# A three-stage software pipeline over sequences: the barrier between loop bodies is replaced by two alternating sets of semaphores, and four of 16 scan units pass into the next body

## What was changed

1. Every semaphore exists twice (Phase 0 and Phase 1), and bodies use the two sets in turn. In the middle of a body (the step "turn") each engine drains and reports; the set of the body before is then cleared, and the gate of the next body is raised. An engine begins its next body with a wait on that gate and a drain, and waits for the signals of the body before only where it uses its data or its banks.
2. The last four of 16 scan units (12 to 15) with mamba_y3, the output projection and its layer norm move from SECOND to the head of THIRD, in the next body. The buffers of the mamba stage are not doubled: the new projection waits for the carried units.
3. ORDER is a new interleaving. The loop holds two bodies per turn, so its code is twice as long.

```diff
+CUT = 12
-SECOND = (["mamba_x", "mamba_xi", "mamba_z", "mamba_conv", "mamba_bc", "mamba_dt", "mamba_sp"]
-          + [s for u in range(NU) for s in ([f"mamba_s{u - 2}"] if u > 1 else []) + [f"mamba_m{u}"]
...
-THIRD = (["xattn_c", "xattn_x", "xattn_kv", "xattn_q", "xattn_s0"]
+def units(a, b):
+
+    return [s for u in range(a, b + 2) for s in
+            ([f"mamba_s{u - 2}"] if u - 2 >= a else []) + ([f"mamba_m{u}"] if u < b else [])
+            + ([f"mamba_c{u - 1}"] if a <= u - 1 < b else []) + ([f"mamba_u{u}"] if u < b else [])
+            + ([f"mamba_y{(u - 2) // NP}"] if u - 2 >= a and (u - 2) % NP == NP - 1 else [])]
+
+SECOND = (["mamba_x", "mamba_xi", "mamba_z", "mamba_conv", "mamba_bc", "mamba_dt", "mamba_sp"] + units(0, CUT))
+THIRD = (units(CUT, NU) + ["mamba_out", "mamba_ln", "xattn_c", "xattn_x", "xattn_kv", "xattn_q", "xattn_s0"]
...
 ORDER = """
-    mamba_x attn0_x mamba_xi xattn_x mamba_z xattn_c mamba_conv attn0_q mamba_bc xattn_q mamba_dt mamba_sp attn0_k
...
-    ffn0_m3 mamba_m15 mamba_u14 mamba_u15 mamba_c14 mamba_c15 mamba_s13 ffn0_out mamba_s14 mamba_y3 moe_ln ffn0_ln
-    mamba_s15 mamba_out ffn0_res mamba_ln
+    mamba_m12 mamba_m13 attn0_x mamba_u12 mamba_c12 mamba_u13 attn0_q attn0_k mamba_m14 mamba_c13 mamba_u14
+    mamba_m15 mamba_s12 mamba_u15 attn0_v mamba_s13 mamba_x attn0_s0 attn0_s1 mamba_xi mamba_c14 mamba_c15 mamba_y3
+    attn0_t0 mamba_s14 mamba_s15 attn0_s2 mamba_z mamba_conv mamba_out mamba_ln xattn_c mamba_bc attn0_t1 mamba_dt
+    attn0_s3 mamba_sp xattn_x mlstm_c xattn_kv attn0_o0 attn0_t2 xattn_q attn0_t3 attn0_s4 attn0_s5 xattn_s0
+    xattn_s1 attn0_t4 attn0_s6 attn0_s7 attn0_t5 attn0_o1 mamba_m0 mamba_m1 mamba_u0 attn0_t6 attn0_t7 attn0_o2
...
+    moe_t0 moe_t1 mamba_s9 moe_s3 moe_t2 mamba_c10 mamba_c11 ffn0_out moe_t3 moe_o0 moe_o1 mamba_s10 mamba_s11
+    mamba_y2 ffn0_ln moe_out moe_y ffn0_res moe_ln
...
+        class Phase:
+
+            def __init__(self, k):
+                self.full = [sem(f"bank_full{i}_{k}") for i in range(NBANK)]
+                self.free = [sem(f"bank_free{i}_{k}") for i in range(NBANK)]
...
@@ the engines: the head of each body, and the step "turn" @@
+                    pe.wait_ge(gate(k), 1)
+                    pe.drain()
...
+                        if s == "turn":
+                            pe.drain().then_inc(sig("passed"), 1)
...
@@ the clearing of the semaphores @@
+                        if s == "turn":
...
+                            sp.wait_ge(sig("passed"), 4)
+                            sp.sem_clear(was.all)
+                            sp.sem_inc(gate(1 - k), 1)
...
@@ ScalarE, where the projection of the next sequence waits for the carried units @@
                         elif s == "mamba_x":
+                            if rest(steps):
+                                act.wait_ge(sig("dBx_ready"), rest(steps))
                             copy_out("x3T", mT)
                         elif s == "mamba_xi":
+                            if rest(steps):
+                                act.wait_ge(sig("dA_ready"), rest(steps))
+                                act.wait_ge(sig("y_summed"), rest(steps))
...
@@ the loop, here of TensorE @@
-                with pe.Fori(2, NB) as b:
-                    run(ORDER)
-                    pe.drain().then_inc(arrived, 1)
-                    pe.wait_ge(go, b + 2)
...
+                with pe.Fori(3, NB - 1, 2):
+                    run(ORDER, ORDER, 1)
+                    run(ORDER, ORDER, 0)
```

More of the change, by code:

```diff
@@ L119, in part, with nth, made_units, rest @@
+    mamba_y2 ffn0_ln moe_out moe_y ffn0_res moe_ln
+""".split()
+assert sorted(ORDER) == sorted(FIRST + SECOND + THIRD + ["turn"])
+def nth(steps, u):
+    return u - CUT if u >= CUT else u + rest(steps)
+def made_units(steps):
+    return rest(steps) + (CUT if "mamba_x" in steps else 0)
+def rest(steps):
+    return NU - CUT if "mamba_out" in steps else 0
 def part(*stages):
-    return [s for s in ORDER if any(s in st for st in stages)]
+    return [s for s in ORDER if s == "turn" or any(s in st for st in stages)]
@@ L298, in build, with __call__, gate, __init__ @@
         s_set = sem("set_up")
[L300 to L312, removed]
+        arrived = sem("arrived")
+        class Phase:
+            def __init__(self, k):
+                self.full = [sem(f"bank_full{i}_{k}") for i in range(NBANK)]
+                self.free = [sem(f"bank_free{i}_{k}") for i in range(NBANK)]
+                self.chain = {n: sem(f"{n}_done_{k}") for n in ("dve", "act", "pool")}
+                self.signals = {n: sem(f"{n}_{k}") for n in SIGNALS}
+                self.other_gate = sem(f"gate_{1 - k}")
+                self.all = range(self.full[0].num, self.other_gate.num + 1)
+                assert len(self.all) == 2 * NBANK + 4 + len(SIGNALS)
+            def __call__(self, name):
+                return self.signals[name]
+        phases = [Phase(0), Phase(1)]
+        def gate(k):
+            return phases[1 - k].other_gate
+        setup_act, setup_dve, setup_pool = (sem(f"setup_{n}") for n in ("act", "dve", "pool"))
         class Ring:
-            def __init__(self, steps):
+            def __init__(self, steps, phase, past=None):
                 self.at, filled, freed, nxt = {}, [0] * NBANK, [0] * NBANK, 0
+                self.phase, self.past = phase, past
                 last = [None] * NBANK
@@ L333, in __init__ @@
                         nxt = i + 1
+                self.last = last
             def open(self, pe, name):
@@ L337, in open @@
                 if before:
-                    pe.wait_ge(bank_free[before[0]], before[1])
+                    pe.wait_ge(self.phase.free[before[0]], before[1])
+                elif self.past and self.past.last[i]:
+                    before = self.past.last[i]
+                    pe.wait_ge(self.past.phase.free[before[0]], before[1])
                 return banks[i]
             def full(self, name):
-                return bank_full[self.at[name][0]]
+                return self.phase.full[self.at[name][0]]
             def made(self, eng, name):
                 i, n, _, _ = self.at[name]
-                eng.wait_ge(bank_full[i], n)
+                eng.wait_ge(self.phase.full[i], n)
                 return banks[i]
@@ L388, in _, with run @@
                 mm = pe.matmul
-                def run(steps):
-                    ring = Ring(steps)
+                def run(steps, before, k):
+                    sig, was = phases[k], phases[1 - k]
+                    past = Ring(before, was)
+                    ring = Ring(steps, sig, past)
+                    pe.wait_ge(gate(k), 1)
+                    pe.drain()
                     def transposes(name, src, kt=TT):
@@ L419, in run @@
                     for s in steps:
[L420 removed]
+                        if s == "turn":
+                            pe.drain().then_inc(sig("passed"), 1)
+                        elif s == "attn0_x":
+                            if "ffn0_m0" in before:
+                                pe.wait_ge(was("x0_ready"), 16)
                             transposes("x0T", x0)
@@ L629, in run @@
                             u = int(s[7:])
[L630 to L633, removed]
+                            k, ng = nth(steps, u), u % NP
+                            pe.wait_ge(sig("hc_ready"), k + 1)
+                            if ng == 0 and k:
+                                pe.wait_ge(sig("y_taken"), k // NP)
+                            elif ng == 0 and made_units(before):
+                                pe.wait_ge(was("y_taken"), made_units(before) // NP)
                             for g in range(4):
-                                last = mm(ybank[32 * g:32 * g + 32, 0:T], sumi[:, :], hs[u % 2][:, g, :],
+                                last = mm(ybank[32 * g:32 * g + 32, 0:T], sumi[:, :], hs[k % 2][:, g, :],
                                           start=(ng == 0), stop=(ng == NP - 1))
@@ L809, in _, with run @@
                 A = act.activation
-                def run(steps):
-                    ring = Ring(steps)
-                    link = Chain(act, chain["act"])
+                def run(steps, before, k):
+                    sig, was = phases[k], phases[1 - k]
+                    past = Ring(before, was)
+                    ring = Ring(steps, sig, past)
+                    link = Chain(act, sig.chain["act"])
+                    act.wait_ge(gate(k), 1)
+                    act.drain()
                     def rstd(ag, ln, rs, eps, stats, ready):
@@ L846, in run @@
                     for s in steps:
-                        if s == "attn0_x":
+                        if s == "turn":
+                            act.drain().then_inc(sig("passed"), 1)
+                        elif s == "attn0_x":
+                            if "ffn0_c3" in before:
+                                past.made(act, "c3")
                             copy_out("x0T", xT[:, :, :])
```

(92 more changed lines are left out.)

351 lines of the change are left out of this document (167 added, 184 removed).

## What the kernel has to compute

```python
for b in range(32):
    x = x_in[b]                                   # 256 x 256, float32
    # layer 0
    x = layernorm(x + causal_attention(x))        # 16 heads of 32
    x = layernorm(x + mlstm(q=x, k=ctx[b], v=...))# 8 heads, gates from x and ctx
    x = layernorm(x + layernorm_affine(columns_ffn(x) + x))  # top-1 of 16 columns
    # layer 1
    xz = x @ in_proj.T                            # mamba, 512 inner channels, 16 states
    xc = silu(conv4(xz[:, :512])); z = xz[:, 512:]
    dt, B, C = softplus(...), ..., ...            # from xc
    h_t = exp(dt_t * A) * h_(t-1) + dt_t * B_t * xc_t   # scan over 256 tokens
    y = (sum_state(h_t * C_t) + D * xc) * silu(z)
    x = layernorm(x + y @ out_proj.T)
    x = layernorm(x + cross_attention(x, ctx[b], mask))  # 16 heads of 16
    out[b] = layernorm(x + expert_attention(top half of the tokens of x))
```

## Baseline

| quantity | value |
|---|---|
| median time of three runs | 6760.84 us |
| profiled execution, time / span | 6768.47 us / 6766.8 us |
| TensorE matmul busy | 5308.8 us (78%) |
| TensorE weight load busy | 3631.9 us (54%) |
| VectorE busy | 4721.1 us (70%) |
| ScalarE busy | 3918.8 us (58%) |
| GpSimd busy | 301.6 us (4%) |
| mean granted TensorE clock | 0.869 of full speed |
| a steady body, by GpSimd's first step in two bodies (3027.47 and 3232.36 us) | 204.9 us |

### One profiled run, no edit

The page is one execution under the profiler, slowest core; times in us unless marked ns, Lnnn a source line. Parts: engine busy times, 40 slices in busy tenths (PEclk is TensorE's granted clock), DMA queues, the critical chain, the costliest instruction groups (busy, mean ns, idle before and its releaser), DMA issues. The chain is left out here.

```text
span 6766.8 us, 106263 instructions
## 1 busy us (share of the span) xinstructions
PE 5308.8 (78%) x40130; PEld 3631.9 (54%) x40130; DVE 4721.1 (70%) x7338; ACT 3918.8 (58%) x9287; POOL 301.6 (4%) x239
## 2 busy tenths in 40 slices
PE   5688787877778877878877878877878787788866
PEld 3455555555555555555555555555555555555544
DVE  2666678676677676677676777666786766777765
ACT  3456555656556565556565656565566565566553
POOL 0000000000000000000000000000000000000000
PEclk8688888898888898888898888898888888888977
DMA  1111111111111111111111111111111111111110
GB/s 62 54 48 46 50 41 45 54 47 48 48 40 48 56 45 51 43 41 52 55 45 45 44 45 52 49 46 50 41 46 54 48 48 48 39 49 56 45 49 12
DMA packets 132076, 318.28 MB, mean 47 GB/s; under 512 B 12576, under 2 KB 80312, under 8 KB 123216
## 3 DMA queue, kind: packets, MB, share of 16 engines
q1 hardware_dynamic: 131536, 310.76, 14.0%
HBM read 267.69 MB, written 42.99 MB: 46 GB/s over the span
## 5 line engine op out<-in xcount | busy, mean ns | idle before, releaser
L1318 DVE TENSOR_TENSOR_SCAN second<-second 128x1024 f32<-128x1024 f32 x512 | 1153.6, 2279 | 21.3 <-ACT second L995 17.7
L995 ACT ACTIVATE second<-second,anew 128x255 f32<-128x255 f32 x2048 | 855.9, 509 | 191.5 <-DMA second<-dt_rows 191.1
L1311 DVE TENSOR_TENSOR second<-second 128x1024 f32<-128x1024 f32 x512 | 611.2, 1214 | 430.5 <-DMA second<-dx_rows 423.9
L1323 DVE TENSOR_TENSOR second<-second 128x1024 f32<-128x1024 f32 x512 | 633.9, 1263 | 0.1
L635 PE MATMUL ybank<-second,sumi 128*32 128x256 f32 x4096 | 373.1, 441 | 282.8 <-DVE second L1323 274.9
L1024 ACT ACTIVATE third<-bank,xnm 128x256 f32<-128x256 f32 x1024 | 396.7, 482 | 169.8 <-DVE xnm L1367 165.0
L868 ACT ACTIVATE first<-bank,nmx 128x256 f32<-128x256 f32 x512 | 246.9, 482 | 337.1 <-DVE nmx L1155 331.2
L1292 DVE SCALAR_TENSOR_TENSOR second<-second,convw 128x256 f32<-128x256 f32 x384 | 160.6, 481 | 396.4 <-ACT second L829 394.2
L397 PE MATMUL bank<-ident,x 128*128 128x128 f32 x640 | 125.0, 342 | 369.7 <-issue 223.4
L1367 DVE TENSOR_REDUCE xnm<-bank 128x4 f32<-128x1024 f32 x256 | 309.0, 1218 | 66.1 <-PE bank L669 66.1
L1482 POOL TENSOR_TENSOR x<-x,pbr 128x512 f32<-128x512 f32 x32 | 100.0, 3124 | 5147.5 <-DVE x L1135 5147.5
(11 more groups left out here) (291 smaller groups left out, 11944.9 us busy)
## 6 DMA issues: line engine op xcount, KB each, us to landing
second<-dt_rows SPq DMA_DIRECT2D x128, 512.0 KB
second<-dx_rows SPq DMA_DIRECT2D x128, 512.0 KB
first<-in_wproj SPq DMA_DIRECT2D x32, 1024.0 KB, 4.9
first<-in_wcols SPq DMA_DIRECT2D x32, 1024.0 KB, 4.9
second<-bc_rows SPq DMA_DIRECT2D x256, 128.0 KB, 3.0
dt_rows<-second SPq DMA_DIRECT2D x128, 128.0 KB
dx_rows<-second SPq DMA_DIRECT2D x128, 128.0 KB
x<-in_x SPq DMA_DIRECT2D x33, 256.0 KB, 2.8
```

Of the source, the lines that this page charges most:

```text
L995: last = A(dA[u % 2][:, g, 1:T], dtR[ct % 2][:, g, 1:T], ACT.Exp, scale=anew[:, 4 * ct + g, ng:ng + 1])
L1311: TTn(hs[u % 2], dxR[ct % 2], brep[:, ng, :].unsqueeze(1).to_broadcast([P, 4, T]), ALU.mult).then_inc(sig("dBx_ready"), 1)
L1318: dve.tensor_tensor_scan(flat, dA[u % 2].rearrange("p g t -> p (g t)"), flat, 0.0, ALU.mult, ALU.add).then_inc(sig("scanned"), 1)
L1323: TTn(hs[u % 2], hs[u % 2], crep[:, u % NP, :].unsqueeze(1).to_broadcast([P, 4, T]), ALU.mult).then_inc(sig("hc_ready"), 1)
```

## Expected

VectorE's busy and idle time was taken to set the body: 147.4 + 25 + 16 = 188 us, 16 less. With TensorE the next limit, 14 us over 30 bodies was taken: 6760.8 - 420 + 10 = 6350 us, range 6140 to 6600.

## Measured

Change in run time: +2.3%.

The changed kernel takes 6911.7 us, the kernel before 6757.6 us beside it: ratio 1.0227, interval 1.0209 to 1.0244. It is slower by 2.3%, where 6% faster was forecast.

The account below looks back on a forecast made before the run.

Parts of the forecast that it names:

- They leave the dense stretch and fill the head: Four carried scan units, 19 us of VectorE work (about 22 with gating and layer norm), move from dense stretch to head.
- 41 idle us: VectorE's idle time in the first 69.8 us of a body, where it has only 28.67 us of work.
- 16 idle us elsewhere stay: In the other 135.0 us of a body, VectorE's 16 us of idle time were counted as unchanged.
- 25 us in the head: At the start of a body, 25 of VectorE's 41 idle us were estimated to stay after the carry.
- 4.7 us of a nearly empty core: At each body boundary, VectorE's last normalisation to TensorE's first transposes; gates and drains were to keep part of it.
- The way in which the prediction said that it could end slower: Carried units, x4, cross-attention and expert stage set the body's end: 3 us more per body, 6850 us; slower 0.10.

## Looking back

### Why the prediction was wrong

The main cause: taking the last four of the 16 scan units out of the end of a body did not make that end shorter, and in their new place they stood nearly alone. With two semaphore sets but nothing carried and the old list, the kernel took 6634 us (ratio 0.982). With the four units carried as well, and the old list unchanged otherwise, it took 7249 us (1.071). There the stretch that the units had left stayed as long as it was (33.7 us on the mean from the gate after unit 11 to its end, 33.3 before the units left it), the carried units added 19.5 us, and only 1.1 us came back ahead of the next convolution; the period went from 199.9 to 220.0 us. The new interleaving won back a little over half of the loss, and the changed kernel stands at 6912 us (1.023).

- **"They leave the dense stretch and fill the head" was the step that failed.** The prediction let four units of VectorE work leave the end of the body and counted that stretch as shorter by their time. In the kernel before, these units ran while the column and expert stages waited for each other: 32.4 us with VectorE busy for 29.66. With the carry alone that stretch takes 32.2 us with 15.27 busy: it is set by the chain of those stages, and VectorE waits up to 7.27 us for one TensorE step in it. The head could not take the units for nothing either. Its 41 idle us are two holes, about 13 us ahead of mamba's convolution and 28.8 us between it and the first scan unit. The carried units hold the only set of mamba buffers, so the next projection waits for them and they can only stand in the first hole. The second stayed: 28.8 idle us before, 27.0 after. The prediction named this very wait, but expected 16 us of the head to be filled, more than the first hole has.
- **"16 idle us elsewhere stay" was the term of the sum that was most off.** The idle time of VectorE per period was forecast as 25 us in the head and 16 elsewhere, 41 in all; a period of the changed kernel shows 59.4. The head, with the carried units, has 31.3 of them (27.0 + 3.2 + 1.1), 6 more than forecast. The rest has 28.1 (27.8 + 0.3), 12 more: from the first unit to the gate after unit 11 the kernel before needs 103.6 us and idles for 11.1, the changed kernel 127.4 and 27.8. The new list covers the chain at the end by spreading units 4 to 11 over it, and pays in this middle.
- **The barrier was judged rightly, and its removal gained by itself.** The prediction read 4.7 us of a nearly empty core at the boundary. With the barrier removed and nothing carried, the mean period fell from 204.8 to 199.9 us; about 1.2 of these 4.9 us come from the loop, which jumps back half as often. With the barrier put back into the changed kernel the time was 6960 us in place of 6912.
- **Not seen: the jump of the loop.** The loop holds two bodies, and in the changed kernel the periods with a jump take 212.5 us, those without 206.1. With 14 bodies in each turn the kernel took 6845 us, 67 us less for 12 jumps, and was still 1.3% slower than before. The jump is no new cost: the kernel before jumps in every body, inside the gap of the barrier. With the barrier put back into the changed kernel a jump adds only 1.7 us (212.0 against 210.3), so it takes back part of what the barrier's removal would give.
- **The way in which the prediction said that it could end slower came close in time.** It gave 6850 us, by a period that grows 3 us because the path over the carried units, cross-attention and the expert stage sets the end. The period grew by 4.4. Which of two chains binds in the changed kernel, that path or mamba's own cycle of projection, rows, units and next projection, isn't settled. For the cycle speaks that loads of constant rows, which started the first unit 2.6 us earlier, shortened the period by 2.8.
- **TensorE's clock doesn't explain the carry's loss.** From before to changed, the mean granted clock fell from 0.869 to 0.832 and TensorE's busy time rose by 144 us. But with the carry alone that busy time was 5339 us, 37 more than with the barrier's removal alone (5302), while the time was 614 us longer. What the clock adds in the new sequence wasn't measured apart, and there it may matter: from the first unit to the gate after unit 11, 802 matmuls took 100.2 us at a clock of 0.79, where 797 had taken 84.6 us at 0.86.

Keeping the new steps up to the first unit and the old sequence behind it gave 6804 us. So behind the first unit the new sequence costs 108 us against the old one, and what is left, 170 us over the barrier's removal alone, belongs to the carry with the new head. A sign of the first part: the time that VectorE's scans waited, most of it for ScalarE's exponentials, was 21.3 us in the whole kernel before and 16.6 us with the old sequence behind the new head, but 145.7 us in the changed kernel. A further interleaving, with units 10 and 11 between alternating steps of the expert gate and the column layer, gave 7153 us, so the time depends much on the list, and a sequence in which the carry wins isn't excluded. Buffers of their own for the next projection, which would let it pass the carried units, were not tried.

### What to carry to other kernels

Before work is moved across a body's boundary, split the idle time that it shall fill at each step that needs the same buffers: only the part on the right side of that step can be filled, and a shift around a cycle with one set of buffers doesn't shorten the cycle. Ask next what the moved work covered in its old place: where it ran in the waits of a chain, taking it away leaves the chain as long as it was. When a change has several parts, price them apart: here the barrier's removal gave 1.8%, and the carry with its new order took back more than twice that.

### What the runs showed of the hardware

- A jump back of the loop costs 5.6 us in the changed kernel (67 us for 12 jumps), and ScalarE showed 6.11 us of idle time there with no release to wait for. The cost depends on what else the engines do at that place: with the old list and no barrier, periods with a jump are 2.4 us longer (201.2 against 198.8), with the new list and a barrier 1.7 us. The Trainium skill, "Runtime: NRT & Kernel Launch", section "Instruction fetch mechanics", says that a taken branch to a page outside the fetched window stalls until a DMA has brought it. The runs agree in direction: the packets of the two instruction queues (q8 and q14) fell from 575 to 509 when the turns of the loop fell from 14 to 2. They don't go by the number of jumps alone, as the kernel before, with 30 turns, shows 540.
- Of four loads of 512 KB that repeat rows over partitions, the first scan unit needs the first two. It started 14.9 us after their first issue where they followed the stores, and 18.7 us after it where they were issued right behind the stores and did not wait for them.
- Where TensorE was busy for 4.32 of 19.5 us, its granted clock was 0.50, the 1.2 GHz level; in the window ahead, with 22.43 of 32.2 busy, it was 0.96. The Trainium skill, "TensorE: Matmul & The Clock Gate", section "What's actually happening", says that an idle array drops to that level, and this trace agrees for a stretch in which it was nearly idle.
